# The first attention layer of a four-layer model: two lanes of tiles rewritten as one program of streams

## The edit

The two blocks of the first layer become one, without the barrier between them. Each engine runs one program over all tiles. First come the queries and the hidden layer for four tiles at a time (512 tokens as the moving operand), with the context's norms, keys and values between them; the hidden layer is produced already transposed. Then 32 units of cross attention follow (a quarter of a tile each, four pairs of heads and batches), with their stages spread over successive steps and the scores three units ahead. The self attention of tiles 0 to 3, 4 and 5, and 6 and 7 is put between the units at fixed steps; that of the last two tiles comes at the end. In it the query and key weights are multiplied with each other once, and the value and output weights likewise.

In a unit the mask is added and the extreme of each row found in one VectorE instruction on 256 columns. GpSimd multiplies the probabilities with the reciprocals of their sums before they are transposed. In the mix the values are the stationary operand (64 columns) and the probabilities the moving one (128 columns), so that the result is already transposed for the output product.

```diff
-CUTS_OF_A = [0, 4 * D, 4 * D + DC * 1024, width(PARAMS_A)]
+CUTS_OF_A = [sum(length(s) for _, _, s in PARAMS_A[:n]) for n in (0, 2, 3, 7, 8, 9, 10, len(PARAMS_A))]
...
+    HALVES = [Tiles(0, 4), Tiles(4, 8)]
+    SETS = [Tiles(0, 4), Tiles(4, 6), Tiles(6, 8)]
+    A_UNITS = 4 * TILES
+    CHUNKS = 2 * HB
...
+    work = Work(REGION)
+    QT0, KT0, V0 = work(BATCH, 8, SEQ), work(TILES, 512), work(TILES, 256)
+    at = work.at
+    HIDDEN_T = [work(HB, 512), work(HB, 512)]
+    end_of_hidden = work.at
+    CTX0, CTXT0 = [XN_ALL[:, 0:4, :], XN_ALL[:, 4:8, :]], [work(DC, 512), work(DC, 512)]
+    TANH0, MASK0 = [work(512), work(512)], [work(512), work(512)]
+    G0, F0 = work(DC, D), work(DC, D)
+    NATURAL = HIDDEN_T[0].rearrange("p a b -> p (a b)")[:, 0:3 * DC * D].rearrange("p (n j d) -> p n j d", n=3, j=DC)
+    XNA = HIDDEN_T[1].rearrange("p a b -> p (a b)")[:, 0:TILES * D].rearrange("p (t d) -> p t d", d=D)
+    work.at = at
+    SM0 = [work(4, KEYS) for _ in range(4)]
+    PT0 = [CTXT0[0].rearrange("p a b -> p (a b)"), CTXT0[1].rearrange("p a b -> p (a b)")]
+    OT0 = [TANH0[0][:, 0:D], TANH0[0][:, D:2 * D]]
+    LEAST0, SUMS0, RECS0 = ([sb(f"{x}_{n}", [P, 4]) for n in range(4)] for x in ("least", "sums0", "recs0"))
+    old_weights = Work(PARAM[:, CUTS_OF_A[3]:CUTS_OF_A[4]])
+    QG, ATT, SX = old_weights(DC, 512), old_weights(4, SEQ), old_weights(DC, BATCH)
+    MOST_A, SUMS_A, RECS_A, SHARE_A = (old_weights(4) for _ in range(4))
+
...
+    def a_sync(sp):
+        sp.dma_start(X[:, 0:4, :], dram["x"][:, 0:4, :]).then_inc(S("x 0"), 16)
+        for n in (0,):
+            sp.dma_start(PARAM[:, CUTS_OF_A[n]:CUTS_OF_A[n + 1]], dram["params_a"][:, CUTS_OF_A[n]:CUTS_OF_A[n + 1]])\
+                .then_inc(A_LOADED[n], 16)
+        sp.dma_start(CONST[:], dram["consts"]).then_inc(S("consts"), 16)
+        sp.dma_start(X[:, 4:8, :], dram["x"][:, 4:8, :]).then_inc(S("x 1"), 16)
+        for n in (1, 2):
...
+    def a_vector(dve):
+        c = Chain(dve, S("vector"))
+        nc.vector.memset(W1Q[:], 0.0).then_inc(S("zeros"), 1)
+
+        def first_norm(g):
+            dve.wait_ge(S(f"x {g}"), 16)
+            for t in HALVES[g].tiles:
+                c.go(nc.vector.bn_stats(AllTiles.bn[:, t, :], X[:, t, :]))
+            tiles_rstd(c, HALVES[g], twice=True)
+            if g == 0:
+                dve.wait_ge(A_LOADED[0], 16)
+            for t in HALVES[g].tiles:
+                c.go(nc.vector.scalar_tensor_tensor(XNA[:, t, :], X[:, t, :], AllTiles.mean_var[:, t, 0:1], A["l0x_ln_g"],
+                                                    ALU.subtract, ALU.mult))
+            c.settle()
+            for t in HALVES[g].tiles:
+                nc.vector.scalar_tensor_tensor(XNA[:, t, :], XNA[:, t, :], AllTiles.rstd[:, t:t + 1], A["l0x_ln_b"],
+                                               ALU.mult, ALU.add).then_inc(S("x normed"), 1)
...
+        def gate(n):
+            g, chunk = n // HB, n % HB
+            hidden = HIDDEN_T[g][:, chunk, :]
+            dve.wait_ge(S("tanh"), n + 1)
+            c.do(nc.vector.scalar_tensor_tensor(hidden, TANH0[n % 2], 1.0, bank(2 * (n % 2) + 1), ALU.add, ALU.mult))
+            nc.vector.scalar_tensor_tensor(hidden, hidden, 0.5, bank(2 * (n % 2)), ALU.mult, ALU.mult)\
+                .then_inc(S("gated"), 1)
...
+        first_norm(0)
+        first_norm(1)
+        norm_ctx(0)
+        norm_ctx(1)
+        for n in range(CHUNKS):
+            gate(n)
+            if n % 2 == 0 and n // 2 + 2 < TILES:
+                norm_ctx(n // 2 + 2)
+            if n >= 9 and n % 2:
+                add_down((n - 9) // 2)
+
+        def least(u):
+            t, k = u // 4, u % 4
+            if k == 0:
+                dve.wait_ge(S(f"mask {t % 2}"), 16 * (t // 2 + 1))
+            dve.wait_ge(S("scores"), u + 1)
+            if u >= 4:
+                dve.wait_ge(S("turned"), 2 * (u - 3))
+            for r in range(2):
+                for b in range(2):
+                    cut = slice(KEYS * b, KEYS * (b + 1))
+                    nc.vector.tensor_tensor_reduce(SM0[u % 4][:, 2 * r + b, :], bank(r)[:, cut], MASK0[t % 2][:, cut], -1.0,
+                                                   3e38, ALU.add, ALU.min, LEAST0[u % 4][:, 2 * r + b:2 * r + b + 1])\
+                        .then_inc(S("least"), 1)
+
+        def reciprocal(u):
+            dve.wait_ge(S("exp"), 4 * (u + 1))
+            nc.vector.reciprocal(RECS0[u % 4][:], SUMS0[u % 4][:]).then_inc(S("recs"), 1)
...
+        def keep_mix(u):
+            dve.wait_ge(S("mixed"), u + 1)
+            nc.vector.tensor_copy(OT0[u % 2].rearrange("p (r b q) -> p b r q", r=2, b=2),
+                                  bank(4)[:, 0:D].rearrange("p (b r q) -> p b r q", r=2, b=2)).then_inc(S("mix kept"), 1)
+
...
+            dve.wait_ge(S("y"), t + 1)
+            nc.vector.tensor_tensor(X[:, t, :], X[:, t, :], bank(5)[:, 0:D], ALU.add).then_inc(S("x mid"), 1)
+            dve.wait_ge(S("x mid"), t + 1)
+            c.go(nc.vector.bn_stats(AllTiles.bn[:, t, :], X[:, t, :]))
+
+        def self_attention(s):
+            group = SETS[s]
+            n, cols = group.count, group.cols
+            tiles_rstd(c, group)
...
+                nc.vector.tensor_reduce(SX[:, i, group.batches], XNT_ALL[:, i, group.tokens].rearrange("p (b k) -> p b k", k=SEQ),
+                                        AX, ALU.add).then_inc(S("l0a sums"), 1)
+            yield
...
+        add_down(4)
+        dve.wait_ge(S("folded"), 2)
+        least(0)
+        add_down(5)
+        least(1)
+        reciprocal(0)
+        least(2)
+        reciprocal(1)
+        add_down(6)
+        add_down(7)
+        aside = [self_attention(s) for s in range(len(SETS))]
+        for w in range(3, A_UNITS + 6):
+            if w < A_UNITS:
+                least(w)
+            if w <= A_UNITS:
+                reciprocal(w - 1)
+            if 0 <= w - 4 < A_UNITS:
+                keep_mix(w - 4)
+            if w >= 9 and (w - 6) % 4 == 3:
+                residual((w - 6) // 4)
+            for s in STEPS_ASIDE.get(w, ()):
+                next(aside[s])
+        in_turn(aside[2], aside[1])
...
+    STEPS_ASIDE = {22: (0,), 24: (0,), 27: (0,), 28: (0,), 29: (0,), 30: (0,), 31: (0,), 32: (1,), 33: (0,), 34: (0, 1),
+                   35: (1,), 36: (1,)}
+
+    PARTS_ASIDE = {20: (0, 0), 21: (0, 1), 23: (0, 2), 24: (0, 3), 30: (1, 0), 31: (1, 1), 33: (1, 2)}
...
+            keep_queries(g)
+        for n in range(CHUNKS):
+            act.wait_ge(S("hidden"), n + 1)
+            if n >= 2:
+                act.wait_ge(S("gated"), n - 1)
...
+        def exps(u):
+            for n in range(4):
+                act.wait_ge(S("least"), 4 * u + n + 1)
+                nc.scalar.activation(SM0[u % 4][:, n, :], SM0[u % 4][:, n, :], ACT.Exp, bias=LEAST0[u % 4][:, n:n + 1],
+                                     scale=-1.0, accum_out=SUMS0[u % 4][:, n:n + 1]).then_inc(S("exp"), 1)
+
+        def keep_turned(u):
+            for r in range(2):
+                act.wait_ge(S("turned"), 2 * u + r + 1)
+                if u >= 2:
+                    act.wait_ge(S("mixed"), u - 1)
+                nc.scalar.copy(PT0[u % 2][:, 512 * r:512 * (r + 1)], bank(2 + r)).then_inc(S("probsT"), 1)
...
+        for w in range(A_UNITS + 3):
+            if w >= 3:
+                keep_turned(w - 3)
+            if w < A_UNITS:
+                exps(w)
+            if w in SCALAR_ASIDE:
+                aside(*SCALAR_ASIDE[w])
+        for s, part in ((1, 2), (2, 0), (2, 1), (2, 2)):
+            aside(s, part)
...
+        def hidden(n):
+            g, chunk = n // HB, n % HB
+            for m in range(2):
+                at = 2 * (n % 2) + m
+                banks.wait(at)
+                last = product(bank(at), lambda i: A["l0x_w1"][:, i, columns_of(m, chunk):columns_of(m, chunk) + P],
+                               lambda i: XNT_ALL[:, i, HALVES[g].tokens], DC)
+                banks.until(at, S("gated"), n + 1)
+            last.then_inc(S("hidden"), 1)
...
+        def down(t):
+            at = 4 + (3 + t) % 4 if t >= 4 else 7
+            pe.wait_ge(S("gated"), HB * (t // 4 + 1))
+            banks.wait(at)
+            product(bank(at)[:, 0:D], lambda i: HIDDEN_T[t // 4][:, i, t % 4 * P:(t % 4 + 1) * P],
+                    lambda i: A["l0x_w2"][:, i, :], HB).then_inc(S("down"), 1)
+            banks.until(at, S("down added"), t + 1)
...
+        def turn_weights():
+            pe.wait_ge(A_LOADED[6], 16)
+            for n, at in enumerate((4, 5, 6)):
+                banks.wait(at)
+                for j in range(DC):
+                    for i in range(DC):
+                        last = nc.tensor.transpose(bank(at)[:, j * D + i * P:j * D + (i + 1) * P],
+                                                   A["l0a_wqkv"][:, i, n * D + j * P:n * D + (j + 1) * P], ident)
+                last.then_inc(S("weights turned"), 1)
+                banks.until(at, S("weights kept"), n + 1)
+
```

(164 more changed lines are left out.)

377 lines of the change are left out of this document (234 added, 143 removed).

## What the kernel has to compute

```python
def _L0_xattn_ref(x, context, mask, ...):      # 16 heads of 64, one key/value head
    xn = layer_norm(x, ln_g, ln_b)
    cn = layer_norm(context, cln_g, cln_b)
    q = (xn @ Wq).reshape(b, n, HEADS, DIM_HEAD).transpose(0, 2, 1, 3) * scale
    k, v = jnp.split(cn @ Wkv, 2, axis=-1)
    sim = jnp.einsum('bhid,bjd->bhij', q, k) + mask[:, None, :, :]
    attn = jax.nn.softmax(sim, axis=-1)
    out = jnp.einsum('bhij,bjd->bhid', attn, v)
    out = out.transpose(0, 2, 1, 3).reshape(b, n, INNER) @ Wout
    val, gate = jnp.split(xn @ W1, 2, axis=-1)
    return out + jax.nn.silu(gate) * val @ W2

def _L0_attn_ref(x, w_qkv, w_fc, b_fc, gamma, beta):
    q, k, v = jnp.split(jnp.einsum('bsd,ed->bse', x, w_qkv), 3, axis=-1)
    att = jax.nn.softmax(jnp.einsum('bqd,bkd->bqk', q, k) * scaling, axis=-1)
    y = jnp.einsum('bqk,bvd->bqd', att, v)      # the values are summed, each row times its own sum
    h = x + jnp.einsum('bqd,ed->bqe', y, w_fc) + b_fc
    return (h - mean(h)) * rsqrt(var(h) + LN_EPS) * gamma + beta

x = x + _L0_xattn_ref(_layernorm(x), ctx_1024, mask_BxSxS2_ff0, ...)
x = x + _L0_attn_ref(_layernorm(x), ...)
```

## Baseline

| quantity | value |
|---|---|
| median time of 3 runs | 2310.37 us (2307.36 to 2322.16) |
| span of the profiled execution (the time of this execution alone was not taken) | 2335.2 us |
| PE busy | 1739.6 us, 74% of the span |
| PEld busy | 1280.8 us, 55% |
| DVE busy | 872.2 us, 37% |
| ACT busy | 628.1 us, 27% |
| POOL busy | 189.7 us, 8% |

### Profiler output for the unedited kernel

The page is one execution under the profiler, slowest core; times in us unless marked ns, Lnnn a source line. Parts: engine busy times, 40 slices in busy tenths (PEclk is TensorE's granted clock), DMA queues, the critical chain, the costliest instruction groups (busy, mean ns, idle before and its releaser), DMA issues. The chain is left out here.

```text
span 2335.2 us, 25212 instructions
## 1 busy us (share of the span) xinstructions
PE 1739.6 (74%) x9334; PEld 1280.8 (55%) x9334; DVE 872.2 (37%) x2915; ACT 628.1 (27%) x1433; POOL 189.7 (8%) x192
## 2 busy tenths in 40 slices
PE   4988888896299748823799989839997367753994
PEld 3775657575277525512466656627886245542773
DVE  5244454434310145686355532310011444451111
ACT  1322324232022014424344433302221122221210
POOL 0000000000300122300122000020000100002002
PEclk9789999877599869955788869959999565555997
DMA  4010000102534130000000000034543200013342
GB/s 197 1 44 1 24 21 1 44 1 81 211 129 149 58 74 27 1 0 24 13 19 28 1 1 1 1 144 166 172 169 127 66 19 19 1 39 111 110 136 82
DMA packets 58780, 146.63 MB, mean 63 GB/s; under 512 B 16069, under 2 KB 40674, under 8 KB 50082
## 3 DMA queue, kind: packets, MB, share of 16 engines
q1 hardware_dynamic: 54050, 132.43, 16.6%
q0 software_dynamic: 4608, 12.59, 1.7%
HBM read 124.09 MB, written 20.89 MB: 62 GB/s over the span
## 5 line engine op out<-in xcount | busy, mean ns | idle before, releaser
L344 PE MATMUL PS<-work 128*128 128x256 f32 (+6 forms) x2880 | 607.6, 373 | 18.1 <-PEq L269 10.9
L344 PEld LDWEIGHTS PS<-work 128*128 128x128 f32 (+2 forms) x2880 | 485.6, 190 | 139.7 <-issue 37.1
L344 PE MATMUL PS<-params,work 128*128 128x256 f32 (+1 forms) x928 | 223.0, 393 | 21.8 <-DVE X L1434 19.6
L1179 ACT ACTIVATE work<-PS,work 128x256 f32<-128x256 f32 (+2 forms) x248 | 121.8, 491 | 378.0 <-PE PS L344 378.0
L344 PEld LDWEIGHTS PS<-params,work 128*128 128x128 f32 x928 | 171.5, 212 | 63.0 <-issue 34.5
L344 PE MATMUL PS<-work,params 128*128 128x128 f32 (+4 forms) x416 | 134.9, 490 | 22.5 <-DMA work<-ctxT 16.7
L950 POOL DMA_INDIRECT slots_in<-XN_all,work x48 | 50.4, 1049 | 1134.8 <-DVE work L1071 1121.1
L344 PE MATMUL PS<-params,XNT_all 128*128 128x512 f32 x256 | 124.0, 641 | 24.9 <-DVE work L691 24.3
L1197 DVE TENSOR_TENSOR work<-PS,work 128x256 f32<-128x256 f32 (+2 forms) x78 | 33.0, 423 | 256.3 <-PE PS L344 256.3
L1187 DVE COPY work<-PS 128x256 f32<-128x256 f32 (+2 forms) x56 | 22.3, 440 | 256.1 <-PE PS L917 256.1
L344 PEld LDWEIGHTS PS<-work,params 128*128 128x128 f32 (+2 forms) x416 | 77.5, 229 | 53.9 <-issue 29.7
(11 more groups left out here) (348 smaller groups left out, 2368.8 us busy)
## 6 DMA issues: line engine op xcount, KB each, us to landing
work<-l2f_experts SPq DMA_DIRECT2D x28, 1024.0 KB, 5.3
work<-l0f_experts SPq DMA_DIRECT2D x14, 1024.0 KB, 5.3
work<-l3f_experts SPq DMA_DIRECT2D x14, 1024.0 KB, 5.2
slots_out<-work SPq DMA_DIRECT2D x68, 128.0 KB
work<-ctxT SPq DMA_DIRECT2D x16, 512.0 KB
work<-slots_in SPq DMA_DIRECT2D x62, 128.0 KB, 2.1
params<-params_a SPq DMA_DIRECT2D x1, 5696.0 KB, 21.9
params<-params_e SPq DMA_DIRECT2D x1, 4354.0 KB, 30.2
```

The costliest lines, as they stand in the source:

```text
L344: last = nc.tensor.matmul(out_, lhsT(i), rhs(i), start=(first and i == 0), stop=(last_ and i == n - 1))
L1179: nc.scalar.activation(HT[n % 2][:, j, :], PS[:, k % 4 * 512:k % 4 * 512 + size], ACT.Gelu, bias=B1[n % 2][:, j:j + 1]).then_inc(S("gelu"), 1)
```

## On the chip

The kernel now needs 7.8% less time.

The changed kernel takes 2139.05 us (median of 4 runs, 2136.51 to 2143.41), the kernel before 2316.26 us in the same comparison (4 runs, 2307.36 to 2322.4). The ratio is 0.9218, 95% interval 0.9161 to 0.9275: 177 us less, where 98 were forecast from a median of 2310 us. Executions over 1.5% above the fastest of the same kernel, which the kernel before has at times at a lower granted clock, are left out of every comparison of times.

A forecast was written before the change was run, and what follows sets the result against it. TensorE was taken to bound the layer; 46 us of idle time, 50 of work and 10 of earlier start, less 8 for the clock, gave 98 us less: 2212 us, range 2165 to 2262 us.

The forecast's parts named there:

- TensorE bounds the layer: First layer: TensorE limits where the change acts, busy 434 of 500 us from 40 to 540 us.
- 50 us less work: TensorE in the layer: mix, transposes that go and folded self attention together save 50 us.
- Pairing on the two halves of the array: Half-height or half-width stationary operands alternating between array halves might run side by side: another 30 us off, outside the sum.
- The terms of the 50 us: TensorE work: mix about 24 us, transposes of mixed rows 10.9 and hidden layer 9.3, folded self attention 6.
- The mix was to gain 24 us: Cross attention mix: 512 instructions at 0.114 us on 128 columns instead of 0.160 us, about 24 us less.
- The folded self attention was to gain 6 us: Self attention with weights multiplied together beforehand: an estimated 6 us less TensorE work.
- The transposes that fall away: TensorE transposes no longer needed: 10.9 us for the mixed rows, 9.3 us for the hidden layer.
- The clock would cost 8 us: Layer: a denser TensorE may be granted less clock, priced at 8 us against the change.
- 56 us less by idle time and an earlier start: Layer: TensorE idle time falls from 66 to 20 us, 46 less; first products start about 10 us earlier.
- GpSimd and VectorE stay off the path: Units: GpSimd needs 2 x 1.04 us beside some 6 us of TensorE; VectorE's fused instructions do not limit either.
- The way to a slower kernel, half clock through the 32 units: Units at the lower clock take 12 us instead of 6, adding about 190 us: about 2400 us; chance of slower 0.03.

## Afterwards

### Why the prediction was right in direction and wrong in size

The main cause of the measured outcome: TensorE is what limits this layer, and the change took about 180 of some 549 us from it in three parts. Its work at full clock fell from 405 to 306 us, its idle time from about 102 to 56 us, and what its reduced clock adds from an estimated 42 to 7 us. The work is the largest part, and over half of it, 54 us, is one effect: score matmuls on different row halves and mix matmuls on different output halves of the array run side by side. With all of them put on one half, at the same counts and shapes, the layer's work at full clock was 360 us instead of 306, and the kernel took 2179.32 us instead of 2139.05: 40 us of the 177 hang on it (45 us in the length of the layer in the traces).

- **TensorE bounds the layer: right.** The stretch that follows takes 1764 us before and 1769 after; the layer went from 570.9 to 368.7 us in the profiled executions, and TensorE is busy for 120 of 130 us in its units.
- **50 us less work: about half of it.** It was 99 us. Pairing on the two halves of the array was named and left out of the sum, as another 30 us; it is 54 us of work and 40 us of time. That it was not counted is the first step that failed.
- **The terms of the 50 us: near in sum by luck.** Without pairing the work fell by 45 us, but not where it was forecast. The mix was to gain 24 us, because an instruction of 128 columns took 0.114 us where one of 64 took 0.160; it gains 2 us (63 us before, 61 with all matmuls on one half). The 0.160 was a mean over stretches at both clock levels. Within a group at full clock one started every 0.112 us with 64 columns and one every 0.109 with 128, so turning the operands round saves almost nothing by itself; it makes the pairing possible. The folded self attention was to gain 6 us and gained about 18 (42 to 24 us). The transposes that fall away gave 17 us, near the 20 forecast, though 9.3 of these were read from the transposes of the context, which stay; those of the hidden layer took 8.5. About 7 us came from scores and transposes of the probabilities in groups twice as large, which the sum did not have. These sizes are estimates from the records of the traces, each instruction from its start to the next, at the clock granted then.
- **The clock would cost 8 us: the wrong sign.** This is the second step that failed: it gave back about 35 us. TensorE was granted more in the changed layer, 0.97 instead of 0.87 in the traces, and 1.00 in most of the units. Waits are what goes ahead of the lower level: before every fall in the layer, in all eight traces, TensorE had just waited, for 0.99 us or longer. With the masks, the minimum and the division given to VectorE in plain instructions, waits of 3.75 us were followed by groups that took nearly double, and the clock over the layer was 0.92. With all matmuls on one half, more work but no more waits, it stayed at 0.97. But not every wait does it, nor always the same one: seven waits of 1.3 to 1.9 us in the changed kernel's units (190 to 320 us) were followed by no fall, and two executions of the kernel before, 2335 and 2372 us long, have nearly the same work (405 and 401 us) and idle time (102 and 99 us) and yet 65 and 102 us added by the clock. What decides between them stays open. The Trainium skill, "TensorE: Matmul & The Clock Gate", section "What's actually happening", says that "the default state is throttled, and activity releases the throttle"; by that rule, the traces agree in the direction, fewer waits and more clock. From 90 to 110 us of the first trace of the kernel before they do not: TensorE was busy for all of these 20 us, at half clock.
- **56 us less by idle time and an earlier start: nearly right.** TensorE's first product began at 25.2 us before and at 18.5 us after, 7 us earlier instead of 10. Behind it, idle time fell by 41 us (80 to 39) where 46 were forecast. 39 us remain where 20 were expected; 18 of them lie in the tail, behind the last unit's output product (340.9 to 368.7 us), and 10 in the units from 190 to 320 us.
- **GpSimd and VectorE stay off the path: nearly right, and both parts of the change are needed for it.** GpSimd takes 1.044 us per instruction, as expected. VectorE still holds TensorE up a little: of TensorE's 10 idle us from 190 to 320 us, 8.7 end with VectorE's residual sum at the end of a tile. With VectorE dividing instead of GpSimd the kernel takes 2155.5 us; with the mask and the minimum as separate instructions too, 2183.94 us, about 45 us more than the change.
- **The way to a slower kernel, half clock through the 32 units:** it did not come; from 190 to 320 us, which is most of them, the clock was 1.00.

### What to carry to other kernels

Where a matmul uses half of the rows or half of the columns of the array, put its partner on the other half: here eight score instructions took the time of four, and sixteen of the mix that of eight. The score matmuls on the two row halves wrote to two PSUM banks here, the mix on its two column halves to one; row halves in one bank were not tried. Before taking a mean duration from a profile, see at which clock the instructions ran; better take start-to-start distances from a stretch at full clock. Where TensorE is the limit and has short waits, count on two gains from their removal: the wait itself, and the clock that it may cost (14 us of clock beside 32 us of waits, when VectorE was given the masks, the minimum and the division).

### What the runs showed of the hardware that was not expected

- The order within a unit matters less for pairing than expected. Four score instructions of one half ahead of four of the other still ran as pairs (1.07 us for eight, as with neighbours on different halves); with eight mix instructions of one half ahead of eight of the other, the second half started with the fifth of the first, and sixteen took 1.52 us instead of 1.03.
- The kernel before spread between 2306 and 2374 us, and between its two traces the clock in the layer makes the difference (0.87 and 0.81), with two and four stretches of 34 us at the lower level after the same short waits (0.3 and 1.0 us); the changed kernel's four runs lie within 7 us.
- The fused mask and minimum takes 0.42 us on 256 columns, and four of them start 0.35 us apart, about what one plain instruction on as many columns takes (0.42 us, means of the kernel before).
